# Causal attention in a 12-layer kernel: order and placement of the row-maximum looks

## The edit

In every pair the look at head half 1 now comes before that of half 0, and `per_unit` puts both looks of a pair into one unit; units with one look are gone. Then `weigh(u, 0)`, on row groups 0 and 1, is followed by a look on groups 2 and 3, and `weigh(u, 1)`, on groups 2 and 3, by a look on groups 0 and 1. The number of looks, of products and of reductions is as before.

```diff
--- before.py
+++ after.py
@@ -3039,10 +3039,10 @@
     GROUPS, UNITS, KEEP, LAG, AHEAD = 4, 16, 4, 3, 4
     spans = [[(0, 0, P)], [(0, P, P), (1, 0, P)], [(0, 2 * P, P), (1, 0, 2 * P)], [(0, 3 * P, P), (1, 0, 2 * P), (2, 2 * P, P)]]
     looks = [(i, kind, key, w, js, gp) for i in range(TB) for kind, key, w in spans[i]
-             for js in (((1, 0, 3, 2),) if w == P else ((1, 0), (3, 2))) for gp in range(2)]
+             for js in (((1, 0, 3, 2),) if w == P else ((1, 0), (3, 2))) for gp in (1, 0)]
     LOOKS = len(looks)
 
-    per_unit = [(0, 1, 2, 2) * 3 + (0, 1, 0, 0)] + [(0, 2, 2, 2) + (0, 1, 2, 2) * 2 + (0, 2, 2, 0)] * 2
+    per_unit = [(0, 2, 2, 2) * 2 + (0, 0, 2, 0, 0, 0, 2, 0)] + [(0, 2, 2, 2) * 3 + (0, 0, 2, 0)] * 2
 
     def looks_by(b, m):
         return (b + 1) * LOOKS + (AHEAD if b == 0 else 0) + sum(per_unit[b][:m])
```

## What the kernel has to compute

```python
def _L3_attn_ref(x, Wq, bq, Wk, bk, Wv, bv, Wo, bo, gamma, beta):
    H = 16                                  # heads of 8
    B, T, _ = x.shape                       # 4, 512, 128
    q = split_heads(x @ Wq + bq)
    k = split_heads(x @ Wk + bk)
    v = split_heads(x @ Wv + bv)
    att = jnp.einsum('bhtd,bhsd->bhts', q, k) * (1.0 / math.sqrt(Dh))
    causal = jnp.tril(jnp.ones((T, T), dtype=bool))
    att = jnp.where(causal[None, None], att, -jnp.inf)
    att = jax.nn.softmax(att, axis=-1)
    o = jnp.einsum('bhts,bhsd->bhtd', att, v)
    y = o.transpose(0, 2, 1, 3).reshape(B, T, N_EMBD) @ Wo + bo
    ...
    return (y - mu) * jax.lax.rsqrt(var + EPS) * gamma + beta
...
x = x + _L3_attn_ref(_layernorm(x, axis=-1), L3_attn_Wq, ...)   # layer 10 of 12
```

## Baseline

| | |
|---|---|
| time, median of 3 (lowest, highest) | 1919.76 us (1915.0, 1927.36) |
| profiled execution: its time, its span | 1901.9 us, 1900.2 us |
| TensorE busy over the span; VectorE; ScalarE; GpSimd | 1677.1 us (88%); 59%; 51%; 37% |
| layer's looks ahead of the units, 1540 to 1583 us | TensorE 39.73 us busy, VectorE 33.60 |
| units of batch 0, 1583 to 1627 us | TensorE 42.84 us busy of 44, VectorE 23.28, ScalarE 22.12, clock 1.00 |
| units of batch 1, 1627 to 1674 us | TensorE 46.45 us busy of 47, VectorE 26.03, ScalarE 20.12, clock 1.00 |
| units of batch 2, 1674 to 1720 us | TensorE 44.40 us busy of 46, VectorE 27.17, ScalarE 20.16, clock 1.00 |
| one row-maximum reduction (L3366), 80 in all | 1224 ns (median) |
| one exponential (L3336), 128 in all | 377 to 1025 ns |

### Profiler output for the unedited kernel

One profiled execution on the slowest core, in us unless ns is written; L12 is line 12 of the kernel. 1 busy time (PEld: TensorE's weight loads), 2 busy tenths in 40 slices (PEclk: granted clock), 3 DMA queues, 4 the chain that ended last, 5 costly groups with the idle time before them and its releaser, 6 DMA issues. The chain is left out here.

```text
span 1900.2 us, 50175 instructions
## 1 busy us (share of the span) xinstructions
PE 1677.1 (88%) x19970; PEld 1176.9 (62%) x19970; DVE 1127.5 (59%) x2410; ACT 973.6 (51%) x2317; POOL 706.7 (37%) x947
## 2 busy tenths in 40 slices
PE   6884899775799999999999878999999999999885
PEld 4332899343457888888888753567986655454332
DVE  4544445459657777787785433766658866563424
ACT  4552444458686666676664434334553253445552
POOL 1103311306256766766675301472016611223101
PEclk9997899796799999999999889899999999999998
DMA  7311686000041000000000040524643200000100
GB/s 297 135 42 53 204 243 206 26 1 1 1 155 38 26 15 25 15 15 25 15 25 15 26 200 1 126 84 118 170 131 80 63 1 1 2 2 1 41 1 24
DMA packets 75641, 125.69 MB, mean 66 GB/s; under 512 B 10696, under 2 KB 55120, under 8 KB 73776
## 3 DMA queue, kind: packets, MB, share of 16 engines
q1 hardware_dynamic: 67408, 106.69, 17.6%
q0 software_dynamic: 6912, 15.61, 2.7%
q10 hardware_dynamic: 1088, 0.13, 0.0%
HBM read 83.73 MB, written 38.67 MB: 64 GB/s over the span
## 5 line engine op out<-in xcount | busy, mean ns | idle before, releaser
L2908 DVE SCALAR_TENSOR_TENSOR big<-bank,pack,big 128x256 f32<-128x256 f32 (+2 forms) x384 | 182.8, 477 | 39.3 <-ACT mask L2797 23.5
L2796 ACT ACTIVATE big<-bank,pack 128x256 f32<-128x256 f32 x192 | 91.5, 477 | 128.1 <-PE bank L2604 123.7
L3336 ACT ACTIVATE pt<-bank 128x1024 f32<-128x1024 f32 (+3 forms) x128 | 84.2, 704 | 105.7 <-PE bank L3182 105.5
L3366 DVE TENSOR_REDUCE part<-bank 128x8 f32<-128x1024 f32 (+1 forms) x80 | 95.6, 1220 | 68.2 <-PE bank L3163 68.2
L2129 ACT ACTIVATE pack<-bank 128x512 f32<-128x512 f32 x96 | 57.6, 600 | 152.6 <-PE bank L785 120.6
L2514 POOL TENSOR_TENSOR big<-big,mask 128x256 f32<-128x256 f32 (+1 forms) x128 | 93.8, 733 | 88.6 <-DVE big L2908 54.8
L2604 PE MATMUL bank<-y,pack 128*128 128x262 f32 (+1 forms) x384 | 120.9, 400 | 4.2 <-DVE big L2908 4.0
L2591 PE MATMUL bank<-big 128*128 128x128 f32 x896 | 123.1, 284 | 1.1 <-issue 1.1
L1927 POOL DMA_INDIRECT pack<-results,where x64 | 67.5, 1055 | 150.5 <-PE bank L1998 139.2
L783 PE MATMUL bank<-yh,wl 128*128 128x512 f32 x192 | 112.6, 586 | 7.1 <-DVE a L2289 5.4
L3105 POOL TENSOR_SCALAR_AFFINE_SELECT pt<-pt 128x256 f32<-128x256 f32 x128 | 54.1, 427 | 156.8 <-ACT pt L3336 156.4
(11 more groups left out here) (664 smaller groups left out, 4421.5 us busy)
## 6 DMA issues: line engine op xcount, KB each, us to landing
big<-in_experts SPq DMA_DIRECT2D x46, 516.0 KB, 4.4
big<-in_big SPq DMA_DIRECT2D x1, 9216.0 KB, 25.8
gate<-big SPq DMA_DIRECT2D x32, 256.0 KB
z<-gate SPq DMA_DIRECT2D x16, 512.0 KB, 3.5
pack<-routing SPq DMA_DIRECT2D x60, 128.0 KB, 3.0
wide_sorted<-big SPq DMA_DIRECT2D x5, 1472.0 KB, 13.1
pack<-in_pack SPq DMA_DIRECT2D x1, 5910.5 KB, 21.2
pack<-wide_sorted SPq DMA_DIRECT2D x16, 256.0 KB, 3.1
```

The costliest lines, as they stand in the source:

```text
L2796: nc.scalar.activation(dst3(i), conv_in(i, 0), ACT.Copy, scale=weight(i, 3))
L2908: ins = nc.vector.scalar_tensor_tensor(out=d, in0=conv_in(i, back), scalar=weight(i, 3 - back), in1=d, op0=ALU.mult, op1=ALU.add)
L3336: nc.scalar.activation(dst, src, ACT.Exp, scale=-1.0).then_inc(s["weights"], 1)
L3366: nc.vector.tensor_reduce(dst, src, AX.X, ALU.max).then_inc(s["most"], 1)
```

## Expected

TensorE was taken to bound the stretch, by distance between starts. Masked pairs +3.7 us and unmasked about -1 us sum to +2.7 us (0.15%), giving 1922 us, range 1913 to 1931; within 1% had chance 0.95.

## Timing with the edit

The edit cost 0.59% of the run time.

| | before | with the change |
|---|---|---|
| time, median (lowest, highest) | 1919.12 us (1911.29, 1930.32), 20 runs | 1929.65 us (1918.03, 1942.83), 20 runs |
| ratio to before | | 1.0059, 95% interval 1.0041 to 1.0077 |
| profiled execution: its time, its span | 1901.9 us, 1900.2 us | 1924.83 us, 1923.1 us |

The change costs 0.6%, 10.5 us between the medians. The two profiled executions lie 23 us apart, of which 15 us are already there when the layer begins (first look reduced at 1544.7 and 1559.6 us), so the layer has to be read by itself. From the first product of `weigh` to the start of the last 512-wide value products it took 185.7 us before (1582.2 to 1767.9) and 195.4 us after (1597.4 to 1792.8).

What follows compares the result with a forecast made beforehand.

Steps and rivals of the forecast that it cites:

- TensorE bounds the stretch: Batches 0 to 2 of the units: TensorE busy 42.84 of 44, 46.45 of 47, 44.40 of 46 us; VectorE, ScalarE near half.
- Moving single looks into full pairs leaves TensorE's sum about the same: Across units: moving single looks into full pairs only shifts work between units, leaving TensorE's sum about the same.
- two reductions fit in most units: Units with looks: reductions keep their number, and two of 1.22 us fit in most units.
- Masked pairs lose: Batches 0 to 2: seven masked pairs lose overlap, look to next mask product 1.72 instead of 1.19 us, +3.7 us.
- Unmasked pairs gain: 128-wide units with two unmasked looks: 2.20 us crossed against 2.33 us; about eight pairs turn, about -1 us.
- Single looks wait for the long exponentials: Units with one look wait for 512-wide units' 1.0 us exponentials; hiding waits and score products could save 6.5 us, giving 1913.
- At full clock: Batches 0 to 2 of the units: TensorE was taken to be at full clock.

## Afterwards

### Why the prediction was right in its range and wrong in its sum

The change made the kernel 0.6% slower (1.0059, interval 1.0041 to 1.0077). The prediction gave 1922 us, "within 1%", and a sum of +2.7 us; 10.5 us were measured. That 1929.65 us lies inside the range, 1.4 us under its end, is owed to the width of the range and not to the reasoning: the largest cost is not among its terms.

Some words first. A look is the set of score products that one row-maximum reduction reads; a unit is the step that makes the weights of one block of keys, and 16 units, m = 0 to 15, make a batch; the looks of the next batch stand between a unit's products. Looks and weights share three pairs of PSUM banks in turn, so a product waits until the item three places earlier has been read.

The main cause is that the new placement leaves the 384-wide unit m = 13 of each batch without looks. There ScalarE makes two exponentials and then inverts sums with two activations (0.59 and 0.63 us). With no look to hold TensorE, the next unit's second look arrives early and waits 0.74 us for an exponential behind those inversions; unit m = 14 took 3.82 us where 2.51 stood before. With only the inversion moved one unit later the wait was gone, unit m = 14 took 2.68 us, a batch shrank from 56.6 to 55.55 us and the kernel cost 0.32% instead of 0.6% (1.1 us of that comes from batch 3, which has no looks and where the same line acts too). What a batch shrank by is 1.05 of the 1.9 us by which a batch at full clock had grown (54.72 to 56.6). Most of the rest is the order of the masked pairs. The new placement with the old order inside each pair cost 0.59%; the new order with the old placement cost 0.19% (0.00 to 0.38); the whole change with m = 13 given looks again cost 0.23%, and with the masked pairs put back in their old order as well nothing that can be told from zero (ratio 0.9992, 0.9972 to 1.0013).

- **TensorE bounds the stretch: right as an average, and that was the trap.** It was busy 46.45 of 47 us before. But through the bank ring it waited for ScalarE in the unit behind the one that had lost its looks, and ScalarE's half-busy average hides a chain of about 3.1 us (1693.85 to about 1697.0 us in the trace after: two exponentials, two inversions, one exponential) that ends at a look.
- **Moving single looks into full pairs leaves TensorE's sum about the same: the step that failed.** The products did stay the same, but this term was put at nothing and the wait behind the emptied unit stands in it. With the inversions moved away from the look, and nothing else, a batch took 1.05 us less, 3.2 us over three batches. A smaller miss in the same step is that two reductions fit in most units: the waits of `weigh` for row maxima went from 0.4 to 1.2 us over the three batches.
- **Masked pairs lose: right in mechanism, off in size and in count, in opposite directions.** It said 0.53 us for each of seven, 3.7 us. A masked pair costs 0.33 us more when crossed (4.31 against 3.99 us, and 4.75 against 4.41), and ten pairs of the units are crossed, not seven, since masked looks that stood in different units became pairs too; that makes about 3.3 us. The sum of this term came out near by luck. The 1.72 us it took for the crossed order came from a unit with one masked and one unmasked look; in the changed kernel the distance from the first look to the next mask product is 1.53 us. Uncrossing the four masked pairs of a batch gave 1.33 us back in each of two batches.
- **Unmasked pairs gain: right in sign, small.** A 128-wide unit took 2.12 us against 2.20 to 2.33 us. With looks in m = 13, the masked pairs in the old order and only the unmasked ones crossed, a batch took 54.46 us against 54.72 before.
- **Single looks wait for the long exponentials (its way to a shorter time): not there.** Before the change TensorE waited for exponentials twice in batches 0 to 2, 0.4 us in all, so there was next to nothing to hide.
- **At full clock: the second thing missed.** At full clock the units took 5.9 us longer than before (191.5 against 185.7). The granted clock was 1.00 throughout batches 0 to 2 before; with the change it was at 1.2 instead of 2.4 GHz for a few us at four of six batch ends, which cost 3.8 us of the units in one trace and 0.9 us in the other. Over the four sets of runs with the wait (the change twice, placement alone, and the change with the score products of m = 13 made twice) the median mean clock was 0.941 to 0.942; over the kernel before and the four variants without it, 0.945 to 0.9465. A line through the runs of each kernel (time against mean clock; for the kernel before, the 64 runs taken beside the variants) puts the change at 1924.4 and the kernel before at 1917.3 us at a clock of 0.944: 7.1 us at equal clock, near the 5.9 us counted in the trace. The other 3 to 4 us of the 10.5 go with the lower clock.

The Trainium skill (TensorE: Matmul & The Clock Gate, "What's actually happening") says that a clock gate follows how busy TensorE has been of late, and that one kernel can show different clock histories from run to run. Of the first, no run here shows more than the association told below. The second shows in the traces: the changed kernel had three half-clock batch ends in one trace and one in the other.

What stays open: whether the wait pulls the clock down. For it speaks that 9 of 12 batch ends with the wait were at half clock and none of 15 without it. Against it speaks that four of the five traces without the wait have a half-clock stretch elsewhere in the layer, which cost 1.5 to 1.6 us each, more than the 0.9 us in the second trace of the change. Those four begin during or just behind another wait of TensorE (0.86 to 1.23 us), while waits of the same size passed without a fall in other traces. So it is an association and not a mechanism shown. Making the products of the empty unit twice did not keep the clock up, though TensorE worked more there, but it left the wait in place; no kernel kept the wait and held the clock. How the clock cost outside this layer changes was not resolved, since each kernel has one trace or two.

### What to carry to other kernels

A unit that seems to have slack may be what gives a side engine the time for its own odd job. Before emptying a unit, list what every engine does in it that it does in no other (here two activations of 0.6 us at m = 13), and follow the buffer ring from there: the wait shows one unit later, on another line. And where row tiles are to run side by side, look for instructions that take all rows: here a crossed order gave up the overlap that the plain order had ahead of them, 0.33 us for each masked pair.

### What the runs showed of the hardware

- Here products on other row groups start ahead of products that stand before them in the program. In the kernel before, 16 look records (row groups 0 and 1) precede 4 records of a score product on groups 2 and 3; the trace from 1662.40 us on has 10 of the look, 2 of the score product at 1662.96, 4 of the look at 1663.06, and then the two in turn. The Trainium skill (TensorE: Matmul & The Clock Gate, "The mechanism") states that matmuls start in program order and only weight loads are pulled ahead; for these float32 products in 32-row tiles the trace shows another order of starts.
- Time follows the clock: over the 29 runs of the changed kernel the fitted slope is -1.4 us for each 0.001 of mean granted clock, with a scatter of 2.7 us about the line, and the runs span 1918 to 1943 us. A difference of a few us between two single executions says nothing before the clocks are compared.
- More TensorE work beside a wait did not protect the clock: with the score products made twice in the unit ahead of the wait, all three batch ends fell, to 0.50, 0.73 and 0.73 in the 5 us around the turn.
